# Four experts' constant rows summed on VectorE, attention of batch 0 and the projection of u reordered

## What was changed

Experts 4 to 7 leave `constant_rows`: VectorE forms weighted sums of their W2 rows (`expert_sums`, eight operations of 128x128 for each expert), and five matmuls (`constant_sums`) turn those into rows in the second iteration. The remaining constants of experts 2 and 3 come later in the first part, and the attention of batch 0 comes earlier. In the iterations the projection of u is split in halves that stand between the score tiles, and the first count stands behind two score tiles. The store and the broadcast of the constants move behind copies of batches 2 and 3.

```diff
@@ -46,7 +46,7 @@
 MID_AT, XN_AT, ROUTER_AT, EXP_AT, PREFIX_AT, COUNT_AT = 2, 3, 5, 7, 8, 10
 SCATTER_AT, TAILS_AT, ADD_AT, RES_AT = 11, 29, 52, 4
 NLAST, OWN_AT = 4, 8
-ADD_LATE_AT = 69
+ADD_LATE_AT = 71
 COPY_AT = 3
 NPUT = NBLK - NLAST
 WROW = F + D + T
@@ -124,6 +124,7 @@
         b1_max = sb("b1_max", [P, NE * T])
         b2_rows = sb("b2_rows", [NE, D])
         c_rows = sb("c_rows", [NE, D])
+        sums = sb("sums", [P, 1 + NE // 2, D])
         d_b1 = W1s[:, :, F:]
 
 
@@ -242,6 +243,7 @@
         s_pool0 = sem("pool_constants")
         s_wT_ps, s_wT = sem("weights_transposed_psum"), sem("weights_transposed")
         s_b1_ps, s_b1 = sem("b1T_ps"), sem("b1T_step")
+        s_sum = sem("expert_sums")
         s_c_ps, s_c_rows, s_c_out, s_d = sem("c_rows_ps"), sem("c_rows_ready"), sem("c_rows_stored"), sem("d_loaded")
         first_var, first_rstd = sem("first_mean_var"), sem("first_mean_rstd")
 
@@ -369,11 +371,6 @@
             sp.dma_start(y2[(BATCH - 1) * L * TOPK:, :].rearrange("(a p) d -> p a d", p=P),
                          zrow[:, 0:D].unsqueeze(1).broadcast_to([P, T * TOPK, D])).then_inc(y2_zeroed, 16)
 
-            sp.wait_ge(s_c_rows, 1)
-            sp.dma_start(c_long, c_rows[:, :]).then_inc(s_c_out, 16)
-            sp.wait_ge(s_c_out, 16)
-            sp.dma_start(d_b1[:, :, 0:D], c_long.partition_broadcast(P)).then_inc(s_d, 16)
-
             def copy_rows(b):
                 sp.wait_ge(xs2_ready, b + 1)
                 after(sp, scattered[b % 2], 16 * TOPK * T * (b // 2))
@@ -381,6 +378,12 @@
 
             for b in range(BATCH - 2):
                 copy_rows(b)
+                if b == 2:
+                    sp.wait_ge(s_c_rows, 2)
+                    sp.dma_start(c_long, c_rows[:, :]).then_inc(s_c_out, 16)
+                if b == 3:
+                    sp.wait_ge(s_c_out, 16)
+                    sp.dma_start(d_b1[:, :, 0:D], c_long.partition_broadcast(P)).then_inc(s_d, 16)
 
             def load_block(n):
                 k = n % NSLOT
@@ -705,8 +708,8 @@
             squares(0, 1)
             squares(0, 2)
             scaled_x(1)
+            squares(0, 3)
             evac_xT(1, 1)
-            squares(0, 3)
             silu(1, 0, 1)
             silu(1, 1, 1)
             scaled_x(2)
@@ -803,10 +806,19 @@
                         i = e * T + c
                         nc.tensor.matmul(B_m[0:NE, P:2 * P], b1_cols[:, i, :], W2s[:, i * D:(i + 1) * D],
                                          start=(i == 0), stop=False)
-                if NE - 1 in experts:
+                if NE // 2 - 1 in experts:
                     te.wait_ge(s_ld_b2, 16)
                     nc.tensor.matmul(B_m[0:NE, P:2 * P], ones[0:NE, 0:NE], b2_rows[:, :],
                                      start=False, stop=True).then_inc(s_c_ps, 1)
+
+            def constant_sums():
+                te.wait_ge(s_sum, NE * T)
+                te.wait_ge(pos_step, POS + 1)
+                nc.tensor.matmul(B_m[0:NE, P:2 * P], ones[:, 0:NE], sums[:, 0, :], start=True, stop=False)
+                for e in range(NE // 2, NE):
+                    last = nc.tensor.matmul(B_m[0:NE, P:2 * P], eye8[:, e, :], sums[:, 1 + e - NE // 2, :],
+                                            start=False, stop=(e == NE - 1))
+                last.then_inc(s_c_ps, 1)
 
             def transpose_x(b):
                 after(te, silu_done, 3 * b - 2)
@@ -824,13 +836,14 @@
                                             start=(k == 0), stop=(k == len(PARTS) - 1))
                 last.then_inc(proj_ps, 1)
 
-            def project_u(b, q):
+            def project_u(b, q, halves=range(2)):
                 after(te, silu_done, 3 * b)
-                for c in range(2):
+                for c in halves:
                     for k, (w_part, x_part) in enumerate(PARTS):
                         last = nc.tensor.matmul(B_uv[:, c * 512:(c + 1) * 512], uvT[:, w_part, c * P:(c + 1) * P],
                                                 xT[:, q % 2, x_part, :], start=(k == 0), stop=(k == len(PARTS) - 1))
-                last.then_inc(proj_ps, 1)
+                if 1 in halves:
+                    last.then_inc(proj_ps, 1)
 
             def project_v(b, q):
                 te.wait_ge(silu_done, 3 * b + 2)
@@ -840,9 +853,10 @@
                                                 uvT[:, w_part, E:2 * E], start=(k == 0), stop=(k == len(PARTS) - 1))
                 last.then_inc(proj_ps, 1)
 
-            def scores(b):
-                te.wait_ge(rope_step, ROPE * (b + 1))
-                for j in range(T):
+            def scores(b, tiles=range(T)):
+                if 0 in tiles:
+                    te.wait_ge(rope_step, ROPE * (b + 1))
+                for j in tiles:
                     if not isinstance(b, int) or 4 * b + j >= 2:
                         te.wait_ge(k_step, 8 * b + 2 * j - 3)
                     varies = (2 - j) * P
@@ -881,6 +895,8 @@
                 after(te, pos_step, POS * (b - 1) + 1)
                 if b == 0:
                     te.wait_ge(s_c_rows, 1)
+                if b == 2:
+                    te.wait_ge(s_c_rows, 2)
                 te.wait_ge(xs2_ready, b + 1)
                 for t in range(T):
                     last = nc.tensor.transpose(B_m[:, t * P:(t + 1) * P], rows[:, q % 2, 0, t, 0:D], ident[:, :])
@@ -957,27 +973,30 @@
             constant_rows((1,))
             project_v(0, 0)
             scores(0)
-            constant_rows((2, 3, 4))
+            attend(0, 0, (0, 1))
             transpose_x(1)
-            constant_rows((5, 6))
+            attend(0, 0, (2,))
             project_base(1, 1)
             project_u(1, 1)
-            constant_rows((7,))
-            attend(0, 0, (0, 1))
+            attend(0, 0, (3,))
             transpose_x(2)
-            attend(0, 0, (2, 3))
+            constant_rows((2, 3))
             project_v(1, 1)
+            output(0)
             project_base(2, 2)
-            output(0)
 
             for n, p, a, r, q in pipeline(te):
+                if a == BATCH - 1:
+                    count(1, OLD)
+                scores(a, (0, 1))
                 if a == BATCH - 2:
                     count(0, FIRST)
-                if a == BATCH - 1:
-                    count(1, OLD)
-                scores(a)
                 if p is not None:
-                    project_u(p, q + 1)
+                    project_u(p, q + 1, (0,))
+                scores(a, (2,))
+                if p is not None:
+                    project_u(p, q + 1, (1,))
+                scores(a, (3,))
                 attend(a, q, (0,))
                 if a == BATCH - 2:
                     te.wait_ge(tabA_step, 1)
@@ -999,6 +1018,8 @@
                     project_base(n, q)
                 if a < BATCH - 1:
                     prefix(r)
+                    if r == 1:
+                        constant_sums()
                 else:
                     hidden(0)
                     hidden(1)
@@ -1079,6 +1100,29 @@
                 dve.wait_ge(s_wT, 3)
                 stt(G[:, 1, :], B_o[:, 0:2 * P], w_last[:, :], G[:, 0, :].bitcast(f32), ALU.subtract,
                     ALU.subtract).then_inc(s_wT, 1)
+
+            def expert_sums(e):
+
+                if e == NE // 2:
+                    dve.wait_ge(s_ld_w2, 16)
+                    dve.wait_ge(s_b1, 3)
+                for c in range(T):
+                    i = e * T + c
+                    done = 2 * (i - NE * T // 2)
+                    rows_of_w2 = W2s[:, i * D:(i + 1) * D]
+                    own = sums[:, 1 + e - NE // 2, :]
+                    if done == 0:
+                        ts(sums[:, 0, :], rows_of_w2, b1_max[:, i:i + 1], None, ALU.mult).then_inc(s_sum, 1)
+                    else:
+                        dve.wait_ge(s_sum, done - 1)
+                        stt(sums[:, 0, :], rows_of_w2, b1_max[:, i:i + 1], sums[:, 0, :],
+                                                  ALU.mult, ALU.add).then_inc(s_sum, 1)
+                    if c == 0:
+                        ts(own, rows_of_w2, b1_min[:, i:i + 1], None, ALU.mult).then_inc(s_sum, 1)
+                    else:
+                        dve.wait_ge(s_sum, done)
+                        stt(own, rows_of_w2, b1_min[:, i:i + 1], own,
+                                                  ALU.mult, ALU.add).then_inc(s_sum, 1)
 
             def ln1_stats(b):
                 link = chain(ln1_step, 3, b)
@@ -1442,14 +1486,16 @@
             ln1_stats(1)
             ln1_apply(1, 1)
             ln1_stats(2)
+            expert_sums(4)
             xT_rest(1, 1)
             ln1_apply(2, 2)
             rope_products(1)
             rope_sums(1)
+            gate(0, 0)
+            xT_rest(2, 2)
             dve.wait_ge(s_c_ps, 1)
             cp(c_rows[:, :], B_m[0:NE, P:2 * P]).then_inc(s_c_rows, 1)
-            xT_rest(2, 2)
-            gate(0, 0)
+            expert_sums(5)
             ln2_stats(0)
 
             dve.wait_ge(s_dve0, 1)
```

(14 more changed lines are left out.)

## The program it belongs to

```python
def attn(x, g, uv_w, gamma, beta, w_rel, o_w, res_scale):   # x has been layer-normalized
    norm = jnp.linalg.norm(x, axis=-1, keepdims=True) * D ** (-0.5)
    uv = silu((x / jnp.maximum(norm, EPS) * g) @ uv_w.T)
    u, v, base = uv[..., :E], uv[..., E:2 * E], uv[..., 2 * E:]
    base = rope(base[:, :, None, :] * gamma + beta)
    qk = jnp.einsum('bis,bjs->bij', base[:, :, 0], base[:, :, 1]) + w_rel[idx][None]
    kernel = jnp.square(relu(qk / sqrt_s))
    return x * res_scale + (u * jnp.einsum('bij,bje->bie', kernel, v)) @ o_w.T

def ffn(x, ...):
    probs = softmax(layernorm(x) @ Wr + br)
    scores, idx = jax.lax.top_k(probs, 2)
    full = [relu(xn @ W1[e] + b1[e]) @ W2[e] + b2[e] for e in experts]
    c = jnp.einsum('ef,efh->eh', relu(b1), W2) + b2
    return x + jnp.sum(scores[..., None] * (full[idx] - c[idx] + c.sum(axis=0)), axis=2)
```

## Where the time went without the edit

| What | before |
|---|---|
| median of 3 runs | 315.85 us (lowest 315.74, highest 794.7) |
| profiled execution | 315.43 us, its span 313.7 us |
| TensorE matmul busy | 304.6 us (97%) |
| VectorE busy | 241.6 us (77%) |
| ScalarE busy | 217.1 us (69%) |
| GpSimd busy | 188.0 us (60%) |
| TensorE share of the chain that ended last | 83% |
| granted TensorE clock | 1.00 in every stretch |

### Its profile

How to read it: one execution, slowest core, us unless ns; L and a number is a source line. 1 busy time by engine, 2 the same in 40 slices (tenths; PEclk the granted TensorE clock), 3 DMA queues, 4 the chain that set the end, 5 groups by cost and what they waited for, 6 DMA issues and landing times.

```text
span 313.7 us, 7669 instructions
## 1 busy us (share of the span) xinstructions
PE 304.6 (97%) x2017; PEld 245.1 (78%) x2017; DVE 241.6 (77%) x806; ACT 217.1 (69%) x439; POOL 188.0 (60%) x188
## 2 busy tenths in 40 slices
PE   7899999999999999999999999999999999999996
PEld 7656565757566675755648999989999999999996
DVE  5977569899989999898998778995555555587776
ACT  2688587585757758571553778769888888698761
POOL 5146152188787878858472787877776555455450
PEclk9999999999999999999999999999999999999999
DMA  6985341011110111102043314323433222585654
GB/s 167 254 238 201 110 136 33 0 53 43 38 47 29 60 42 47 46 12 84 17 120 77 82 52 120 97 85 105 107 110 101 79 72 68 153 242 172 213 133 134
DMA packets 40956, 31.20 MB, mean 99 GB/s; under 512 B 5660, under 2 KB 36944, under 8 KB 40916
## 3 DMA queue, kind: packets, MB, share of 16 engines
q1 hardware_dynamic: 35456, 21.88, 25.3%
q0 software_dynamic: 4192, 8.44, 7.9%
q10 hardware_dynamic: 1268, 0.40, 0.6%
HBM read 16.95 MB, written 11.88 MB: 92 GB/s over the span
## 4 chain that ended last, share of the span: by engine, by line
PE 83%; DVE 7%; ACT 3%; issue 3%; DMA 2%; SPq 1%; DVEq 0%; ACTq 0%
PE B_o L933 20%; PE B_uv L922 19%; PE B_o L867 17%; PE B_S L849 5%; PE B_o L876 4%; PE B_uv L839 3%; PE B_uv L831 3%; ACT s_rel L662 3%; PE B_m L804 2%; PE B_m L892 2%; DMA W2s<-L_ffn_W 2%; PE B_xT L823 2%; DVE K L1391 1%; PE B_m L886 1%; PE B_xT L915 1%
## 5 line engine op out<-in xcount | busy, mean ns | idle before, releaser
L568 POOL DMA_INDIRECT y<-u,xb x67 | 67.7, 1010 | 41.5 <-ACT u L695 29.9
L528 POOL DMA_INDIRECT slots<-rows,pos x64 | 68.4, 1068 | 18.1 <-issue 17.8
L933 PE MATMUL B_o<-W2s,K 128*128 x568 | 75.8, 276 | 1.5 <-DVE acc L1192 0.8
L933 PEld LDWEIGHTS B_o<-W2s,K 128*128 128x128 f32 x568 | 69.0, 192 | 3.0 <-issue 2.8
L867 PE MATMUL B_o<-K,v 128*128 128x512 f32 x128 | 60.4, 598 | 0.0
L922 PE MATMUL B_uv<-xbT,t 128*128 128x128 f32 x288 | 38.0, 275 | 0.0
L867 PEld LDWEIGHTS B_o<-K,v 128*128 128x128 f32 x128 | 22.6, 190 | 18.0 <-issue 17.4
L684 ACT ACTIVATE t<-W1s 128x644 f32 x36 | 26.6, 739 | 13.7 <-DVE yd L1397 12.3
L849 PE MATMUL B_S<-qk 128*128 128x512 f32 x64 | 34.2, 616 | 1.3 <-DVE qk L1158 0.3
L922 PEld LDWEIGHTS B_uv<-xbT,t 128*128 128x128 f32 x288 | 35.0, 192 | 0.5 <-issue 0.5
L1391 DVE TENSOR_TENSOR K<-B_uv,t 128x512 f32<-128x512 f32 x36 | 24.7, 687 | 13.2 <-PE B_uv L922 13.2
(11 more groups left out here) (239 smaller groups left out, 634.4 us busy)
## 6 DMA issues: line engine op xcount, KB each, us to landing
xb<-slots SPq DMA_DIRECT2D x71, 65.0 KB, 1.9
x_all<-L_attn_x SPq DMA_DIRECT2D x8, 256.0 KB, 2.9
W1s<-L_ffn_W SPq DMA_DIRECT2D x1, 2048.0 KB, 9.2
rows<-rows SPq DMA_DIRECT2D x8, 256.0 KB, 2.6
x_all<-y SPq DMA_DIRECT2D x4, 512.0 KB, 4.4
out<-acc SPq DMA_DIRECT2D x7, 256.0 KB
y<-u,xb POOLq DMA_INDIRECT x67, 2.4
slots<-rows,pos POOLq DMA_INDIRECT x64
```

The costliest lines, as they stand in the source:

```text
L528: pool.indirect_dma_start(out=slots, out_offset=bass.IndirectOffsetOnAxis(ap=pos[:, q % 2, c:c + 1], axis=0), in_=rows[:, q % 2, c // T, c ...
L568: pool.indirect_dma_start(out=y2, out_offset=bass.IndirectOffsetOnAxis(ap=xb[:, k, D:D + 1].bitcast(u32), axis=0), in_=yb[:, k, :], in_off ...
L933: last = nc.tensor.matmul(B_y[n % 2], hT[:, n % 2, c * P:(c + 1) * P], W2s[:, bass.ds(w + c * D, D)], start=(c == 0), stop=(c == T - 1))
```

## Measured

New time over old: 1.0202, so slower.

The changed kernel takes 322.06 us (median of 10 runs, 321.21 to 323.65), the kernel before beside it 315.72 us: a ratio of 1.0202, 95% interval 1.0179 to 1.0224. It is slower by 6.3 us. The profiled execution took 323.41 us with a span of 321.7 us. TensorE is busy for 306.6 us (95%), VectorE for 250.5 us (78%), ScalarE for 217.2 us and GpSimd for 187.4 us. In the chain that ended last TensorE has 64% and VectorE 18%. The mean granted clock of the changed kernel's twelve recorded executions is 0.988 or 0.989 in six, the profiled one among them, and 0.994 or 0.995 in the other six; that of the kernel before is 0.999 or 1.000.

A forecast was written before the change was run, and what follows sets the result against it. TensorE was taken to bound the kernel, so TensorE time removed less new waits counts: -3.6 + 1.1 + 1.3 + 0.6 - 0.5 = -1.1 us, with gaps about -1.4 us, giving 314.4 us, range 312.6 to 316.1 us.

The forecast's parts named there:

- What bounds the kernel: Where the change acts, TensorE was said to bound the kernel: busy for 97% of the span at the full granted clock.
- Work removed and added: On TensorE, the constants of experts 4 to 7 removed, about 3.6 us; five matmul pairs added later, an estimated 1.1 us.
- The first part: New TensorE waits before the iterations: about 1.0 us at batch 2's transposes for ScalarE, 0.3 us at the base projection.
- The first iteration: VectorE enters this iteration earlier than before; some 0.6 us lost in all, counted together with the next iteration.
- The second iteration: Here the new matmuls were to fill TensorE's wait; some 0.6 us lost in all, counted together with the iteration before.
- The strongest way to the other side: VectorE can't absorb 2 us in either iteration, costing TensorE over 1 us twice; about 316.6 us, no chance of its own.
- The halves of u: Placed between scores in the iterations, they hide ScalarE's wait and give back about 0.5 us over the iterations.
- the sum of -1.1 us: Total over the kernel of matmuls removed and added, new waits, iteration losses and the gain between scores.
- the run's own gaps: Allowance over the whole run, said to be somewhat more, taking the forecast change from -1.1 to about -1.4 us.

## Review

### Why the prediction was wrong

The prediction said 314.4 us, a gain of 1.4 us; the kernel takes 322.06 us and is slower by 6.3 us.

- **What bounds the kernel.** TensorE alone was said to bound it, being busy for 97% of the span. In the iterations VectorE is nearly as full: from 40 to 95 us it is busy for 48.45 of 55 us in the kernel before, and TensorE for 54.59. Some 3 us of VectorE's are two casts that last until a product of GpSimd has ended (1.74 and 1.59 us, in the first iteration 0.17 us).
- **Work removed and added: right.** The matmuls of four experts were put at 3.6 us and the new ones at 1.1 us. At the full clock the new ones take 1.18 us (78.63 to 79.81 us, in the changed kernel with 16 idle matmuls put into the wait ahead of them). At the half clock, in the changed kernel, they took 2.22 us (78.72 to 80.94).
- **The first part: right.** From the first score tile of batch 0 to that of batch 1 the changed kernel needs 22.17 us (17.46 to 39.63), before 24.52 us (16.97 to 41.49): 2.35 us less, against 3.6 less 1.3 us of waits predicted. The transposes of batch 2 alone wait 0.31 us for ScalarE and then take 1.39 in place of 0.60 us.
- **The first iteration: near enough.** 0.6 us were to be lost in the first two iterations together. `output` of the first waits 0.71 us for the gate behind eight sums that take 2.0 us.
- **The second iteration: the step that failed.** "In the second the new matmuls fill the wait" took them for work that is ready. They are the opposite. They stand ahead of `output`, and they wait for `positions`, which VectorE does after the sums, the gate and the softmax. The wait was 3.69 us: the gate had ended at 77.07 us, but `output`, which needs the gate alone, came only behind the new matmuls, at 80.94 us. Moving the matmuls behind two score tiles of the next iteration brought 319.36 us.
- **The clock, which the prediction had no term for.** After that idle time the granted clock was 0.50, that is 1.2 GHz, from about 78.1 to 85 us of the profiled execution, and the output took 3.57 in place of 1.89 us. With 16 idle matmuls in the wait the clock stayed at 1.00 in three of four runs and the kernel took 319.70 us, so the half clock alone cost about 2.4 us by the medians. The Trainium skill ("TensorE: Matmul & The Clock Gate", section "What's actually happening") says that this clock has a half and a full state, set by how busy TensorE has been; the traces agree, with 0.50 and 1.00 as the levels of the whole stretches and the fall late in the idle time.
- **VectorE's room.** "The strongest way to the other side" was that VectorE can't absorb its 2 us in either iteration, and would end at 316.6 us. The kind was right: with the matmuls moved, the sums put behind the positions and two smaller moves undone (the table steps and the late additions), the kernel takes 316.26 us, and with the 16 sums in the iterations left out as well 312.90 us. As an explanation of the 6.3 us that is too small. The path was not only VectorE's own: the sums also delay GpSimd, and VectorE is held at a small operation until GpSimd's product `z` has ended.
- **The halves of u: gained in the scores, lost where VectorE is held.** From the first score tile to the first attention tile the changed kernel takes 5.28 us in the fourth iteration (103.11 to 108.39), before 5.69 us (96.98 to 102.67). But from output to output it is 18.44 us (101.22 to 119.66) against 18.46 us (95.11 to 113.57). VectorE's cast is held until GpSimd's `z` has ended, 15.40 us after the output in both kernels, so TensorE's 0.4 us gain nothing there. The sixth iteration, in which GpSimd has no `z`, takes 17.04 us with the table steps back in their place, before 17.81 us; some 0.4 us of that are the first count's new place behind two score tiles. No run moved the halves alone.
- **Two terms left out, and one without a source.** The table steps moved behind `ln2_apply` no longer fill VectorE's wait for GpSimd, which grew from 0.21 to 1.79 us, and the late additions lengthen the end by 0.8 us. Undoing both, with the matmuls and the sums moved, takes the kernel from 317.72 to 316.26 us. The step from the sum of -1.1 us to -1.4 us, for "the run's own gaps", rests on no row.

The main cause is therefore the place of the new matmuls and of the sums they need: ahead of `output` and ahead of the gate. With both moved, and no work taken away, the kernel takes 317.72 us, so 4.3 of the 6.3 us hang on the order; the 3.69 us stop of TensorE, its half clock and the waits for the gate are what that order costs. Most of it is the place of the matmuls: with them alone moved the kernel takes 319.36 us, and 318.3 us in the two of four runs whose clock stayed full; the place of the sums brings another 0.6 us against those two. Of the rest 1.5 us are the table steps and the late additions. With those undone as well the kernel is level with the one before (316.26 against 316.00 us beside it, ratio 0.9996, 0.9969 to 1.0024): the matmuls that were saved are paid for by VectorE's sums, since without the 16 sums in the iterations it is 3.4 us faster than the one before (312.90 against 316.28 us beside it).

### What to carry to other kernels

Before work is used to fill a wait, look up what it waits for itself: here a filler whose input came later than the thing waited for held back everything behind it in TensorE's stream, `output` from 77.07 to 80.94 us. When work moves from the busiest engine to the next busiest, take the time of both engines in the very stretch, not over the span; here an engine at 77% of the span was at 88% in the iterations. Busy time can hide a wait: an operation that is much longer in one iteration than in another (1.99 against 0.17 us for the same cast) is to be laid beside the other engines' rows. An idle time of TensorE is to be priced with the clock that follows it, and idle matmuls in it show how much of the loss is the clock.

### What had not been expected of the hardware

In the profiled execution of the changed kernel the half clock held for about 6.9 us (78.1 to 85.0) after an idle time of 3.7 us, though TensorE's rows followed each other without a gap from 78.72 us on. That is not so in every execution. Six of the twelve recorded have a mean clock of 0.988 or 0.989 and a median of 322.9 us, six have 0.994 or 0.995 and a median of 322.0 us. From the mean clock and the span, the half clock held for an estimated 7 to 8 us in the first six and 3 to 4 us in the others, the end of the span included. With an idle time of 2.1 us at the same place the mean clock was 1.000 in two of four runs (318.3 us) and 0.995 in two (320.4 and 320.5 us), so that one kernel had two times.

A VectorE cast of 8 columns takes 0.17 us in one iteration and 1.59 to 1.99 us in others, and then ends 0.04 us after a product of GpSimd, with no wait shown ahead of it.
